# Softmax division moved behind the output projection, and two pieces of values moved, in the first of two attention layers

**Profiler page.** One profiled execution on the slowest core, in us unless ns is written; L12 is line 12 of the kernel. 1 busy time (PEld: TensorE's weight loads), 2 busy tenths in 40 slices (PEclk: granted clock), 3 DMA queues, 4 the chain that ended last, 5 costly groups with the idle time before them and its releaser, 6 DMA issues. The chain is left out here.

```text
span 2428.1 us, 42038 instructions
## 1 busy us (share of the span) xinstructions
PE 2321.3 (96%) x15776; PEld 1441.9 (59%) x15776; DVE 1947.7 (80%) x3225; ACT 1742.3 (72%) x2681; POOL 1222.4 (50%) x631
## 2 busy tenths in 40 slices
PE   7999999999999999999999968999999999999997
PEld 5766766767766766667667644544444444444444
DVE  6888888898889888888898885666778877887862
ACT  6777777777777777777777744656777777777774
POOL 2687597696696696696786773321211012011000
PEclk9999999999999999999999987999999999999999
DMA  3000000000000000000000001001000000000001
GB/s 90 14 1 29 14 1 29 15 29 1 15 29 1 15 29 1 15 29 1 1 29 1 1 33 47 1 1 34 25 30 29 1 29 29 1 29 1 1 1 28
DMA packets 26918, 43.24 MB, mean 18 GB/s; under 512 B 3032, under 2 KB 24032, under 8 KB 24672
## 3 DMA queue, kind: packets, MB, share of 16 engines
q1 hardware_dynamic: 26720, 40.56, 4.9%
HBM read 25.87 MB, written 14.68 MB: 17 GB/s over the span
## 5 line engine op out<-in xcount | busy, mean ns | idle before, releaser
L1787 DVE TENSOR_REDUCE la_mxc<-la_ring 128x1 f32<-128x402 f32 x1024 | 536.1, 570 | 139.4 <-PE la_ring L1421 127.2
L725 ACT ACTIVATE SP<-SP 128x1024 f32<-128x1024 f32 (+1 forms) x448 | 441.9, 1010 | 228.4 <-DVE SP L848 228.1
L1617 ACT ACTIVATE la_pT<-la_st 128x1024 f32<-128x1024 f32 (+1 forms) x448 | 454.1, 1025 | 144.1 <-PE la_st L1451 110.7
L718 ACT COPY SP<-S 128x512 f32<-128x512 f32 (+1 forms) x832 | 469.3, 592 | 81.6 <-PE S L498 49.2
L836 DVE TENSOR_TENSOR mxk<-S,mxk 128x512 f32<-128x512 f32 (+1 forms) x704 | 484.3, 688 | 53.8 <-ACT SP L718 6.7
L848 DVE TENSOR_TENSOR SP<-SP,pM 128x1024 f32<-128x1024 f32 (+1 forms) x448 | 499.3, 1134 | 0.7 <-PE pM L560 0.7
L543 PE MATMUL pO<-SP,V 128*64 128x256 f32 x3276 | 397.0, 386 | 15.4 <-DVE OA L856 15.4
L414 POOL TENSOR_TENSOR acc<-SP 128x2048 f32<-128x2048 f32 x63 | 290.0, 4604 | 233.1 <-ACT SP L725 231.9
L496 PE MATMUL S<-qh,cTh 128*128 128x512 f32 (+1 forms) x832 | 344.8, 414 | 1.3 <-DVE mxk L836 1.3
L418 POOL TENSOR_TENSOR acc<-SP,acc 128x2048 f32<-128x2048 f32 x63 | 288.2, 4574 | 107.7 <-ACT SP L725 106.4
L498 PE MATMUL S<-qh,cTl 128*128 128x512 f32 (+1 forms) x832 | 327.8, 394 | 0.0
(11 more groups left out here) (236 smaller groups left out, 3187.5 us busy)
## 6 DMA issues: line engine op xcount, KB each, us to landing
kv_scratch<-kv SPq DMA_DIRECT2D x8, 1664.0 KB, 5.4
la_kvb<-kv_scratch SPq DMA_DIRECT2D x8, 1664.0 KB, 7.0
ctx_tok<-in_ctx SPq DMA_DIRECT2D x8, 768.0 KB
out<-xs SPq DMA_DIRECT2D x4, 256.0 KB, 2.3
xs<-in_x SPq DMA_DIRECT2D x1, 896.0 KB, 9.1
SP<-in_L_xattn_wq SPq DMA_DIRECT2D x1, 512.0 KB, 3.8
SP<-in_L_xattn_wk SPq DMA_DIRECT2D x1, 512.0 KB, 4.6
V<-in_L_xattn_wv SPq DMA_DIRECT2D x1, 512.0 KB, 6.4
```

Source lines behind the costliest of these rows:

```text
L718: nc.scalar.copy(SP[0:w, n % NB, tile_slot(t), :], ring[(KT * n + t) % RING][0:w, :]).then_inc(s_ev, 1)
L725: nc.scalar.activation(tiles, tiles, ACT.Exp).then_inc(ex, 1)
L1617: nc.scalar.activation(pT[0:w, i % 3, :], st[i % 2][0:w, :], ACT.Exp).then_inc(ex, 1)
L1787: nc.vector.reduce_max(mxc[:, c % 2, qt, j, k:k + 1], bank(("M", c, m))[:, 0:CH], AX.X).then_inc(r_dve, 1)
```

**Old kernel.**

- median of 3 runs: 2431.34 us (2430.55 to 2438.07)
- the profiled execution: its time, its span: 2429.99 us, 2428.1 us
- granted clock of TensorE, mean: 0.989
- busy: TensorE matmul, VectorE, ScalarE, GpSimd: 96%, 80%, 72%, 50%
- output projections of the first layer, first and last start: 81.6 us, 1451.3 us
- score matmul 128x512 (three a tile), mean: 0.39 to 0.41 us, overlapping
- subtraction 128x1024 on VectorE, mean: 1.13 us

**Computes.**

```python
normed = hidden_states * rsqrt(mean(hidden_states**2) + EPS) * norm_w
q, k, v = split_heads(normed @ wq), split_heads(kv_states @ wk), split_heads(kv_states @ wv)
attn = softmax(einsum('bhqd,bhkd->bhqk', q, k))      # 16 heads of 64, 256 x 1601
ctx = einsum('bhqk,bhkd->bhqd', attn, v)
return hidden_states + merge_heads(ctx) @ wo         # 1024 -> 128
```

**Patch.** Before, VectorE inverted the denominators, which a product with ones had spread over the partitions as 128 x 256, multiplied the values by them and wrote OA; TensorE projected both heads at once, and VectorE added the result to xs. Now ScalarE copies the undivided values to OA. TensorE projects each head by itself, one into pT and one into pX, and makes the denominators as single columns, with the queries on the partitions. VectorE inverts four columns and adds each head's projection, scaled by them, to xs in four operations. Pieces 2 and 3 of the values of pair n-2 move from behind the next queries to ahead of score tiles 4 to 7, which is behind the first four; the denominators move behind the projection, the last make_v of a pair behind piece 1 of the values, and the addition ahead of the last maximum. The ring of values grows from 20 to 22 slots.

```diff
--- before.py
+++ after.py
@@ -272,7 +272,7 @@
     VP = 4
     VW = VP * P
     NV = NP // VP
-    VR = 20
+    VR = 22
 
     with ExitStack() as ctx:
         def sb(name, shape, dt=F32):
@@ -298,7 +298,7 @@
         acc = sb("acc", [P, TG * 2 * LQ])
         dsum = sb("dsum", [P, 2, 2 * LQ])
         ones = sb("ones", [P, HD0])
-        rden = sb("rden", [P, LQ])
+        rden = sb("rden", [P, 2 * QT])
         wkvh = sb("wkvh", [P, 2 * D], F32R)
         wkvl = sb("wkvl", [P, 2 * D], F32R)
         bkv = sb("bkv", [P, 2 * D])
@@ -335,7 +335,7 @@
         v_mm, v_ev = sem("v_mm"), sem("v_ev")
         pv, o_ev = sem("pv0"), sem("o_ev")
         d_mm, den_r = sem("d_mm"), sem("den_r")
-        y_mm, y_add = sem("y_mm"), sem("y_add")
+        y_mm, y_half, y_add = sem("y_mm"), sem("y_half"), sem("y_add")
         kv_mm, kv_ev, kv_bias, kv_rot, kv_cos, kv_done, kv_out = (
             sem("kv_mm"), sem("kv_ev"), sem("kv_bias"), sem("kv_rot"), sem("kv_cos"), sem("kv_done"), sem("kv_out"))
         padded, ones_set = sem("padded"), sem("ones_set")
@@ -522,6 +522,8 @@
                     else:
                         after(pe, v_ev, i)
                     pe.wait_ge(q_lo, min(n + (2 if beat >= 2 else 1), NP))
+                    if beat == 3:
+                        after(pe, y_add, n - 1)
                     if kt == 0:
                         pe.wait_ge(ct_lo, (m * VP // NP0 + 1) * NG)
                     b, w = m * VP // NP0 % 2, width(kt)
@@ -566,8 +568,8 @@
                     pe.wait_ge(psum_done, 5 * (n + 1))
                 else:
                     pe.wait_ge(fold_done, 5)
-                for h in range(2):
-                    last = nc.tensor.matmul(value_bank(n)[h * HD0:(h + 1) * HD0, LQ:2 * LQ], ones[:], dsum[:, n % 2, h * LQ:(h + 1) * LQ],
+                for i in range(2 * QT):
+                    last = nc.tensor.matmul(pX[:, LQ + i:LQ + i + 1], dsum[:, n % 2, i * P:(i + 1) * P], ones[:, 0:1],
                                             start=True, stop=True)
                 last.then_inc(d_mm, 1)
 
@@ -588,12 +590,14 @@
                 p = n % NP0
                 pe.wait_ge(o_ev, n + 1)
                 after(pe, ct_lo, turned_by(n + 2))
-                after(pe, v_ev, made(n + 2, 1))
+                after(pe, v_ev, made(n + 2, 2))
                 after(pe, kv_ev, kv_done_by(n + 2, (KV_SECOND, KV_THIRD)))
                 after(pe, y_add, n)
                 for qt in range(QT):
-                    last = nc.tensor.matmul(pT[:, qt * D:(qt + 1) * D], OA[:, qt * P:(qt + 1) * P],
-                                            wo_sb[:, p, :], start=True, stop=True)
+                    for h, y in enumerate((pT, pX)):
+                        rows = slice(h * HD0, (h + 1) * HD0)
+                        last = nc.tensor.matmul(y[:, qt * D:(qt + 1) * D], OA[rows, qt * P:(qt + 1) * P], wo_sb[rows, p, :],
+                                                start=True, stop=True)
                 last.then_inc(y_mm, 1)
 
             def context_turn(b, g, bank):
@@ -651,6 +655,9 @@
                 if now and b + 1 < B and p in CTX_AT:
                     after(pe, crossed, n)
                     context_turn(b + 1, CTX_AT[p], pT)
+                if old and n <= NP:
+                    values(n - 2, 2)
+                    values(n - 2, 3)
 
                 if now:
                     for t in GROUPS[1]:
@@ -658,13 +665,6 @@
                     make_v(n, 1)
                 if n + 1 < NP:
                     make_q(n + 1)
-                if old and n <= NP:
-                    values(n - 2, 2)
-                    values(n - 2, 3)
-                    if n < NP:
-                        denominators(n - 2)
-                if n == NP + 1:
-                    denominators(n - 2)
                 if now and p in KV_SECOND:
                     layer1_kv(n, KV_SECOND[p])
 
@@ -679,20 +679,21 @@
                 if n == NP:
                     values(n - 1, 1)
                     values(n - 1, 2)
-                    denominators(n - 2)
                     values(n - 1, 3)
                 if now and p in KV_THIRD:
                     layer1_kv(n, KV_THIRD[p])
 
                 if now:
                     scores(n, KT - 1)
-                    make_v(n, 3)
                 if n == 0:
                     tensor_round(pe, 1)
                 if old:
                     project(n - 2)
+                    denominators(n - 2)
                 if prev and n < NP:
                     values(n - 1, 1)
+                if now:
+                    make_v(n, 3)
                 if now:
                     if n == 0:
                         pe.wait_ge(ct_lo, turned_by(n))
@@ -733,6 +734,11 @@
                         act.wait_ge(pv, 4 * (VP * before + VP - 1) + kb // TG + 1)
                     w = width(kt)
                     nc.scalar.copy(V[0:w, i % VR, :], (pT if beat == 1 else pX)[0:w, :]).then_inc(v_ev, 1)
+
+            def attended_copy(n):
+                act.wait_ge(pv, 4 * n + 4)
+                after(act, y_mm, n)
+                nc.scalar.copy(OA[:], value_bank(n)[:, 0:LQ]).then_inc(o_ev, 1)
 
             def context_copy(b, g, bank):
                 act.wait_ge(ct_mm, b * NG + g + 1)
@@ -775,6 +781,8 @@
                     act.wait_ge(padded, 1)
                 if prev:
                     exps(n - 1, 0)
+                if old:
+                    attended_copy(n - 2)
                 if now:
                     score_copy(n, 4)
                     score_copy(n, 5)
@@ -850,10 +858,8 @@
             def weigh(n):
 
                 dve.wait_ge(d_mm, n + 1)
-                nc.vector.reciprocal(rden[:], value_bank(n)[:, LQ:2 * LQ]).then_inc(den_r, 1)
-                dve.wait_ge(den_r, n + 1)
-                after(dve, y_mm, n)
-                nc.vector.tensor_tensor(OA[:], value_bank(n)[:, 0:LQ], rden[:], ALU.mult).then_inc(o_ev, 1)
+                after(dve, y_add, n)
+                nc.vector.reciprocal(rden[:], pX[:, LQ:LQ + 2 * QT]).then_inc(den_r, 1)
 
             def other_half(n, step):
 
@@ -881,8 +887,15 @@
             def add(n):
 
                 dve.wait_ge(y_mm, n + 1)
-                x = xs[:, n // NP0 * QT * D:(n // NP0 + 1) * QT * D]
-                nc.vector.tensor_tensor(x, pT[:, 0:QT * D], x, ALU.add).then_inc(y_add, 1)
+                dve.wait_ge(den_r, n + 1)
+                for h, y in enumerate((pT, pX)):
+                    if h:
+                        dve.wait_ge(y_half, n + 1)
+                    for qt in range(QT):
+                        x = xs[:, (n // NP0 * QT + qt) * D:(n // NP0 * QT + qt + 1) * D]
+                        last = nc.vector.scalar_tensor_tensor(x, y[:, qt * D:(qt + 1) * D], rden[:, h * QT + qt:h * QT + qt + 1], x,
+                                                              ALU.mult, ALU.add)
+                    last.then_inc(y_add if h else y_half, 1)
 
             def context_low(b, g, bank):
                 dve.wait_ge(ct_hi, b * NG + g + 1)
@@ -931,8 +944,6 @@
                     vector_inverse_rms(dve)
                 if n + 1 < NP:
                     q_low(n + 1)
-                if old and n < NP:
-                    weigh(n - 2)
                 if prev:
                     subtract(n - 1, 4)
                 if now:
@@ -943,17 +954,19 @@
                     maxima(n, [9, 10, 11])
                     if n == 0:
                         vector_turned(dve, 0)
+                if old and n < NP:
+                    weigh(n - 2)
+                    add(n - 2)
+                if now:
                     maxima(n, [12])
                 if n == 0:
                     vector_turned(dve, 1)
-                if old and n < NP:
-                    add(n - 2)
                 if prev:
                     subtract(n - 1, 6)
                 if n == NP:
                     other_half(n - 1, 0)
+                    other_half(n - 1, 1)
                     weigh(n - 2)
-                    other_half(n - 1, 1)
                     add(n - 2)
                 if n == NP + 1:
                     weigh(n - 2)
```

**After the run.** Change in run time: +0.93%.

The changed kernel takes 2455.86 us (median of 4 runs, 2454.63 to 2457.05) against 2434.7 us before on the same chip (median of four runs, 2430.55 to 2438.3): a ratio of 1.0093, with a 95% interval of 1.0079 to 1.0107. It is 21 us slower.

What follows compares the result with a forecast made beforehand. The prediction took VectorE to set the pace, gaining 1.34 us a pair, with TensorE's extra work mostly covered by idle time. It kept 1.0 us over 62 pairs: 2431 - 62 = 2369, said as 2370 us, range 2342 to 2405 us.

Steps and rivals of the forecast that it cites:

- VectorE sets the pace and gains 1.34 us a pair: VectorE, each pair: 2.58 us of reciprocal, multiplication and addition give way to 1.24 us of smaller operations, gaining 1.34 us.
- TensorE stops for 0.96 us in front of a piece of values and for 1.16 us in front of the turn of the maxima; these 2.1 us cover its new work, and 1.0 us a pair is left as gain: TensorE in pairs without next-layer work: 2.1 us idle covers its added passes; over all pairs 1.0 us each remains gained.
- TensorE pays 1.2 us a pair: TensorE's denominators and projection each go from four passes to eight: up to 1.6 us more a pair, taken as 1.2.
- The pairs with second layer work give back part of the gain: Pairs also making the second layer's keys and values: TensorE becomes the limit and part of the gain is lost, unsized separately.
- The strongest way to a slower time: VectorE's last maximum waits for late denominators; TensorE's 1.2 us plus 0.5 us waiting exceed 1.34 saved: 2453 us; slower 0.05.

**Why the prediction missed.**

The forecast was 2370 us, some 62 us faster; the kernel became 21 us slower. The main cause: TensorE, not VectorE, had the last word. The change gave TensorE 0.93 us of work and shape changes a pair (a change of shape is one of the size of the loaded weight tile). Its real slack in the old kernel, measured by making VectorE faster, was 1.02 us in the lightest pairs of heads, about half of that in most of the pairs that also make the second layer's keys and values, next to nothing at two of the eight places in a batch, and 0.6 us on average. The division behind the projection, without the move of the two pieces of values, made the kernel 6 us slower; the other 15 us came only with the move, in the pairs with second layer work.

- *VectorE sets the pace and gains 1.34 us a pair.* VectorE was relieved of 0.99 us of busy time a pair, since a 128x128 multiply-add took 346 ns and not the 270 ns estimated. More important is what that time is worth: in the old kernel, with nothing but VectorE's reciprocal and multiplication made shorter, by 1.52 us a pair, the time fell by 37 us, 0.6 us a pair, not 94 us. VectorE set the pace only until TensorE took over.
- *TensorE stops for 0.96 us in front of a piece of values and for 1.16 us in front of the turn of the maxima; these 2.1 us cover its new work, and 1.0 us a pair is left as gain.* This is the step that failed. The two pauses did shrink, but of each some 0.38 us is TensorE's own pause at a change between weight tiles of 128*128 and 128*64; it is there in every kernel of this study, also where TensorE waits for nobody, and where the granted clock was 0.50 it lasted 0.76 us. The pair they were read from was also one of the longer ones: in most pairs of its kind the second pause was 0.78 to 0.80 us. About 1.0 us of real slack is left of the 2.1 us, and the lightest pairs gave back 1.0 to 1.1 us when VectorE was shortened. The idle column had been added up as slack, and in place of 1.0 us a pair the lightest pairs gained 0.2 to 0.4 us and most others lost.
- *TensorE pays 1.2 us a pair.* Too high. The denominators rose from 0.36 to 0.98 us (eight passes of 0.12 us), and the projection, counted to the start of the next product, went from 0.76 us to 0.65 us plus a pause of 0.42 us before it, since it works on 64 rows; 0.93 us in all. One pause in front of the values shrank from 0.33 to 0.17 us. The light pair's floor on TensorE, 20.28 us with VectorE shortened, rose to 21.09 us, by 0.81 us. That this is the loss was tested on the changed kernel: with six of the eight passes of the denominators left out it took 2410.9 us, 45 us less, with 0.66 or 0.67 us taken from every kind of pair, and with the projection of both heads at once 2434.2 us, 22 us less.
- *The pairs with second layer work give back part of the gain.* They gave back more than the whole: the third pair of a batch went from 22.77 to 23.63 us, the fourth from 22.32 to 23.2 us, while the light pairs gained 0.2 to 0.4 us. Here the move of the two pieces counts, with ScalarE's copy of the values that goes with it. The division by itself cost 6 us, the move by itself 6 us, both together 21 us. With both, ScalarE is held up by late scores, copies the second layer's keys and values late from the bank that the projection needs, and TensorE idles 1.02 us instead of 0.64 us before the projection. That last chain was read from traces, not isolated by a run.
- *The strongest way to a slower time* named 2453 us, near what came, but by luck. Its sum kept VectorE's 1.34 us as saved in full, where VectorE's time was worth less than half of its size, and put 1.2 us on TensorE, where 0.81 us came; and from 90 to 1400 us the turn of the maxima never waited for VectorE in the changed kernel. VectorE did the waiting, 1.42 us a pair, for TensorE's denominators. What the rival had right is that TensorE's added work would not be covered.

A part of the loss that no step of the prediction held is TensorE's clock. In four pairs of the changed kernel the granted clock fell from 1.00 to 0.50 for 3.4 us each, behind an idle time of 1.18 to 1.26 us before the projection, and these pairs took 1.6 to 1.8 us more than their like, 6.7 us in all in the profiled execution.

The Trainium skill says in "TensorEngine Tiling (Array Packing)", section Key Properties, that changing the tiling mode, as opposed to the tile, drains TensorE. The traces agree, with 0.33 to 0.42 us at most such changes, though less or nothing where short products stood before them. The same page, section Instruction Overhead, says that a product over one column has the same latency as one over 60. No trace here sets these two side by side. That a product over one column is not nearly free the traces do show: a pass of the denominators took 0.12 us, little less than a pass of the projection of both heads over 128 columns (0.57 us for four, 0.14 us each).

What stays open: why the clock fell in these four pairs and not in others with the same idle time and the same work, and the chain through ScalarE, for which no kernel was run.

**What to carry to other kernels.**

Before idle time on the busiest engine is counted as slack, take off what it pays anyway: here 0.38 us at a change of the weight tile's shape behind a long product, about five times in a pair. Read it in several pairs, not in one. Measure the slack by shortening the other engine's work at its place; 1.52 us less on VectorE bought 0.6 us. A reduction with ones is cheap as a tail of products of the same shape (0.36 us), and dear as single columns with the data as weights (0.98 us), however little it writes.

**What the runs showed of the hardware.**

- What a change of tile shape costs TensorE hangs on the product before it. Behind products over 256 or 512 columns it paused 0.33 to 0.42 us, between 128*64 tiles and those of 128*128 or 128*65, and ahead of the 64*128 ones; between 128*65 and 128*128 tiles it did not pause. Behind the spread maxima, over 128 columns, it paused 0.17 us; behind the projection, over 128 columns, and the denominators, over one, the values' loads showed no idle time.
- The pause of 0.38 us at such a change lasted 0.76 us where the granted clock was 0.50.
- TensorE's granted clock fell from 1.00 to 0.50 for 3.4 us in the middle of dense work, four times in one execution of the changed kernel, where TensorE had stood for 1.18 to 1.26 us shortly before; other pairs with 1.26 us of idle time kept 1.00.
- Two halves of a product on 64 rows each, into two banks, ran together: their first loads started 0.01 us apart, and eight passes over 128 columns took 0.65 us. Eight passes over one column on 128 rows took 0.98 us.
- A VectorE reciprocal of 128x256 took 1748 ns, one of 128x4 182 ns; a 128x128 multiply-add from PSUM with a scalar for each partition took 346 ns, and a second one behind it ended 0.26 us later (0.61 us for two).
